# Attention: one exponential over three PSUM banks in place of one over two and one over the third

### What does this kernel compute?

```python
scores = jnp.einsum('bhqd,bhkd->bhqk', q, k) / jnp.sqrt(jnp.float32(HD))
scores = scores - slopes[None, :, None, None] * positions[None, None, None, :]
causal = jnp.tril(jnp.ones((s, s), dtype=bool))
scores = jnp.where(causal[None, None, :, :], scores, FORESIGHT)
attn = jax.nn.softmax(scores, axis=-1)
out = jnp.einsum('bhqk,bhkd->bhqd', attn, v)
```

### What does the change do?

`exps` issues one activation over the three banks, once both parts of the unit's scores are done, and adds 2 to the semaphore at its end. All waits on that semaphore keep their values.

```diff
+        exp_banks = banks[:, 2:5, :].rearrange("p a c -> p (a c)")
...
             def exps(n, r):
-                for half, bank, lo, w in ((0, exp_bank0, 0, HU * S), (1, exp_bank1, HU * S, HU * P)):
-                    act.wait_ge(st_done, 2 * n + half + 1)
-                    if not half:
-                        wait_from_1(act, av_done, n - 1)
-                    act.activation(probs[r][:, lo:lo + w], bank, ACT.Exp).then_inc(exp_done, 1)
+                act.wait_ge(st_done, 2 * n + 2)
+                wait_from_1(act, av_done, n - 1)
+                act.activation(probs[r][:], exp_banks, ACT.Exp).then_inc(exp_done, 2)
```

### What did one profiled run look like?

The page is one execution under the profiler, slowest core; times in us unless marked ns, Lnnn a source line. Parts: engine busy times, 40 slices in busy tenths (PEclk is TensorE's granted clock), DMA queues, the critical chain, the costliest instruction groups (busy, mean ns, idle before and its releaser), DMA issues.

```text
span 338.7 us, 6280 instructions
## 1 busy us (share of the span) xinstructions
PE 303.9 (90%) x2206; PEld 243.0 (72%) x2221; DVE 229.6 (68%) x529; ACT 146.7 (43%) x297; POOL 167.0 (49%) x248
## 2 busy tenths in 40 slices
PE   6988898989999999978679999999999999999930
PEld 3764775656667676666468888889888888888820
DVE  3558456787787878737686468495766859676574
ACT  2732154645555456557334354533445353252410
POOL 4940033955544454574064272654727175584822
PEclk9989579999999999999899999999999999999985
DMA  6668692321203030000325004050411405041111
GB/s 183 219 195 281 225 311 28 92 60 38 85 14 99 6 93 7 2 5 2 105 83 174 15 32 157 3 187 0 147 43 44 145 4 187 0 156 65 33 31 31
DMA packets 27524, 30.38 MB, mean 90 GB/s; under 512 B 3010, under 2 KB 18982, under 8 KB 27494
## 3 DMA queue, kind: packets, MB, share of 16 engines
q1 hardware_dynamic: 26996, 29.75, 27.7%
q10 hardware_dynamic: 498, 0.23, 0.3%
HBM read 22.27 MB, written 7.50 MB: 88 GB/s over the span
## 4 chain that ended last, share of the span: by engine, by line
PE 61%; DVE 10%; SPq 10%; issue 8%; DMA 4%; ACT 3%; POOL 3%; POOLq 0%; ACTq 0%; DVEq 0%
PE banks L1230 22%; PE banks L1275 12%; PE banks L1160 5%; PE banks L1187 4%; PE banks L1169 3%; SPq L419 3%; PE banks L1158 3%; POOL silu_w L581 2%; PE banks L1213 2%; PE banks L1173 2%; PE banks L1191 2%; DVE m_neg L807 2%; SPq L394 1%; DMA qk_rows<-qk_parts 1%; PE banks L1225 1%
## 5 line engine op out<-in xcount | busy, mean ns | idle before, releaser
L1230 PE MATMUL banks<-f_hi,up_gate 128*128 128x512 f32 x256 | 97.3, 420 | 1.0 <-DVE hid_w L990 0.5
L807 DVE TENSOR_REDUCE m_neg<-banks 128x2 f32<-128x512 f32 (+1 forms) x96 | 64.6, 687 | 30.3 <-PE banks L1160 29.4
L581 POOL TENSOR_TENSOR silu_w<-silu,wb_sb 128x512 f32<-128x512 f32 x48 | 62.4, 1314 | 23.2 <-ACT silu L722 17.0
L631 ACT ACTIVATE probs<-banks 128x1024 f32<-128x1024 f32 x64 | 48.4, 808 | 35.1 <-PE banks L1169 34.9
L722 ACT ACTIVATE silu<-banks,gate_b 128x512 f32<-128x512 f32 x64 | 43.5, 684 | 42.9 <-PE banks L1230 27.6
L990 DVE SCALAR_TENSOR_TENSOR hid_w<-banks,b_cols,silu_w 128x512 f32<-128x512 f32 x48 | 35.8, 746 | 36.9 <-POOL silu_w L581 34.0
L1230 PEld LDWEIGHTS banks<-f_hi,up_gate 128*128 128x128 f32 x256 | 48.9, 191 | 10.8 <-DVE hid_w L990 1.8
L1275 PEld LDWEIGHTS banks<-down_w,hid_w 128*128 128x128 f32 x384 | 50.1, 191 | 4.6 <-DVE hid_w L990 0.7
L1275 PE MATMUL banks<-down_w,hid_w 128*128 128x128 f32 x384 | 50.5, 275 | 0.5 <-DVE hid_w L990 0.5
L1230 PE MATMUL banks<-f_lo,up_gate 128*128 128x512 f32 x128 | 50.6, 395 | 0.0
L1160 PE MATMUL banks<-k_st,q_st 104*128 104x512 f32 x96 | 48.2, 540 | 2.2 <-issue 2.2
(11 more groups left out here) (160 smaller groups left out, 482.3 us busy)
## 6 DMA issues: line engine op xcount, KB each, us to landing
wb_sb<-w_rows SPq DMA_DIRECT2D x48, 256.0 KB, 4.4
q_st<-qk_rows SPq DMA_DIRECT2D x8, 384.0 KB
k_st<-qk_rows SPq DMA_DIRECT2D x32, 96.0 KB
x_sb<-in_L_attn_x_dram SPq DMA_DIRECT2D x4, 256.0 KB, 4.0
qk_rows<-qk_parts SPq DMA_DIRECT2D x2, 512.0 KB, 3.0
qk_rows<-qk_parts SPq DMA_DIRECT2D x1, 1024.0 KB, 4.5
qk_rows<-xb_sb SPq DMA_DIRECT2D x1, 1024.0 KB, 4.6
qk_rows<-x SPq DMA_DIRECT2D x1, 1024.0 KB, 6.5
```

The lines of the kernel that those rows point to most:

```text
L581: pool.tensor_tensor(silu_w[e % 2][:], silu[e % 2][:], wb_sb[s % 2][:, e, :], ALU.mult).then_inc(silu_w_done, 1)
L631: act.activation(probs[r][:, lo:lo + w], bank, ACT.Exp).then_inc(exp_done, 1)
L807: dve.tensor_reduce(dst, max_bank[k % 2].rearrange("p (h k) -> p h k", h=heads), AX.X, ALU.max, negate=True).then_inc(max_done, 1)
L1230: last = pe.matmul(bank, w, f[s % NF][:], start=(k == 0), stop=(k == 2))
```

### How fast was the old version?

| | before |
|---|---|
| median of the timed runs | 341.93 us |
| the profiled execution | 340.48 us |
| its span | 338.7 us |
| TensorE matmuls busy | 303.9 us (90%) |
| VectorE busy | 229.6 us (68%) |
| ScalarE busy | 146.7 us (43%) |
| GpSimd busy | 167.0 us (49%) |
| TensorE matmuls busy, 115 to 135 us | 19.60 of 20 us, granted clock 1.00 |
| ScalarE busy, 115 to 135 us | 10.85 of 20 us |
| exponentials, line 631 | 48.4 us in 64 instructions |
| line 1158 matmuls (maxima), idle ahead of them | 1.8 us, of it 1.6 us for VectorE |
| line 1158 weight loads, idle ahead of them | 20.1 us |

### What happened to the run time?

New time over old: 1.0397, so slower.

With the single exponential the kernel takes 355.3 us (median of 4 runs, 354.72 to 355.73), against 341.68 us before (4 runs, 340.68 to 342.71). The ratio is 1.0397, with a 95% interval from 1.0362 to 1.0433: 13.6 us slower.

The account below looks back on a forecast made before the run. TensorE was taken to set attention's pace, with the release of ScalarE's readers deciding. 8 x (0.8 + 0.83) = 13 us, less about 1 us, gave 342 + 12 = 354 us, range 349.5 to 357.5 us.

Parts of the forecast that it names:

- The fixed cost saved: On ScalarE, one exponential over 1536 columns takes about 1.46 us against 1.51 us for the pair, 0.05 us less.
- The step from unit 0 to unit 1: In attention, unit 1's scores enter the freed banks 0.8 us later, idle time for TensorE on the path once per batch.
- The product of unit 3: In attention, the second half of unit 3's product waits for GpSimd's second causal select, 0.83 us later once per batch.
- The 1 us taken off for VectorE catching up: In attention, VectorE catches up during the new waits, so TensorE's 1.6 us of waits for it shrink, less about 1 us.
- The expert stage keeps its length: In the feed-forward rounds behind attention, the time stays the same; 0 us added.
- The way to no change: Weight-loader gaps of 20.1 us ahead of the maxima, and VectorE's lead, absorb all new waits: about 341 us; within 0.5%: chance 0.04.

### Why was the prediction right?

The prediction was 354 us, with a range from 349.5 to 357.5; 355.3 was measured.

**The main cause.** Attention works batch by batch, each in four units of four heads, 0 to 3; each unit's scores go through the exponential and are then multiplied with V. One instruction over three banks starts only when the third bank's scores are there, and releases its readers only at its end. The pair (one exponential over two banks, then one over the third) started about 0.4 us earlier (0.76 us after the first of its scores, now 1.20) and let go of the first two banks and the first 1024 columns of the exponentials 0.49 us before its own end. TensorE, which needs the banks for the next scores, and GpSimd, which sets the masked part to zero (the causal select), stand behind that release. Once per batch TensorE has too little else to do between the scores of unit 0 and those of unit 1, and once it waits for GpSimd's second select ahead of unit 3's product. A steady batch grew from 14.48 to 16.08 us. With the single exponential in unit 0 alone it was 15.37 us (347.53 us in all), in unit 3 alone 15.23 (347.74 us), in units 1 and 2 alone 14.49 (341.25 us): the cost stands in two of the four units. With the pair kept but its first half held back until all three banks were filled (the late start alone) a batch was 15.12 us (345.58 us in all), and with the pair kept but its readers released only at its end (the late release alone) 15.30 us (348.43 us): both pay, the release somewhat more.

The Trainium skill, page "PSUM — Partial Sum Buffer", section "PSUM bank collisions raise a hardware error", has as its rule to guard PSUM with semaphores by bank and quadrant. The trace before shows what a guard by bank was worth here: TensorE wrote into banks 2 and 3 from 119.12 us, while the pair's second exponential still read bank 4 until 119.47.

**The fixed cost saved.** The prediction said that 1536 columns take 1.46 us against 1.51 us for the pair and that this gains nothing on an engine with idle time. Measured: 1.45 us, and no gain in the run with units 1 and 2 alone. Right.

**The step from unit 0 to unit 1.** The prediction said that unit 1's scores come later by the exponential's later end: 0.8 us per batch; measured 0.88. Right, a little small. In its own rows the banks' readers end at 118.98 us and the next scores start at 119.12, a step of 0.14 us, for which the forecast had 0.08; the single exponential also started 0.08 us after its scores' end (106.94 to 107.02), not 0.04.

**The product of unit 3.** The prediction said that the second half of this product waits for GpSimd's second select and comes later by as much as the select: 0.83 us, measured 0.70. The select was later by 0.86 us, as said; but before the change the matmuls behind it had not waited for it to the last: they started at 130.27 us, 0.21 us after its end, behind TensorE's own first half of the product. The term took the weight load's start, which came 0.04 us after the select's end, for a sign that the wait was tight. That the two places together came out so close, 1.63 us per batch predicted and 1.60 measured, is partly luck: one term was too small and the other too large.

**The 1 us taken off for VectorE catching up.** The prediction let TensorE's 1.6 us of waits for VectorE ahead of the maxima matmuls shrink by about 1 us. They fell to 0.8 us, in one piece. In the second batch of the profile before, TensorE waited 0.85 us for VectorE ahead of a step of the row maxima, at 73.00 us; in the profile after, this wait is gone, and the batch grew only by 0.61 us. In the steady batches nothing was taken up.

**The expert stage keeps its length.** The prediction let nothing of the change reach the feed-forward rounds behind attention. This step left out TensorE's clock, and in the profiles it missed. In the profile before, TensorE stands idle for 0.81 us between units 0 and 1 of the last batch and for 0.87 us ahead of the last product, and the granted clock stays at 1.00 right behind both:

```profile
147.84 0.71 PE L1169 MATMUL banks<-q_st,k_st 112*128 112x256 f32 x4 [0.81 <-ACT probs L631]
...
157.75 0.64 PE L1187 MATMUL banks<-probs,v_st 128*32 128x256 f32 x8 [0.87 <-ACT o_t L638]
```

After the change these waits are 1.68 and 1.74 us, and behind each the clock falls to about 0.50, which is 1.2 of 2.4 GHz. The last batch has no row maxima of a next one to compute meanwhile, and its waits are longer than the 0.85 us of a steady batch between units 0 and 1. From the timeline of TensorE in the kernel after, the two places, and the same gate matmul at the lower and at the full clock:

```profile
156.76 1.17 PE L1168 MATMUL banks<-q_st,k_st 112*128 112x256 f32 x4 [1.68 <-ACT probs L630]
...
169.16 0.64 PE L1186 MATMUL banks<-probs,v_st 128*32 128x256 f32 x8 [1.74 <-POOL probs L515]
...
170.56 0.63 PE L1229 MATMUL banks<-f_lo,up_gate 128*128 128x512 f32 x1
...
177.29 0.40 PE L1229 MATMUL banks<-f_lo,up_gate 128*128 128x512 f32 x1
```

The slower matmuls behind the first wait cost 1.60 us. From the first gate matmul to the last transposes ahead of the projection it takes 7.59 us (170.17 to 177.76), against 4.51 us before (158.75 to 163.26): 3.1 us, most of the 3.7 us by which the stretch behind the last exponential grew. With the two exponentials put back in the last batch alone the kernel took 350.42 us (ratio 1.0235 in place of 1.0397), so that batch costs 3 to 8 us, more than the 1.6 us of the others.

In the two profiles the growth of the span, 14.7 us, can be parted: 4.7 us are the slower matmuls behind these two waits, and 2.1 us came back ahead of the first exponential, where the program is the same and the mean granted clock of the first 40 us was 0.92 against 0.88. What is left, 12.1 us, is about the 12 us forecast. That the clock also makes up the 1.6 us between the forecast and the measured growth of the median is likely and not shown. The clock falls at other places too, before and after the change. From the last exponential to the end it is 183.0 us in the profile before and 186.7 in the one after, but 184.8 us with the single exponential in units 1 and 2 alone and 186.3 with the pair in the last batch, though in both the clock held at 1.00 behind the last product; with unit 0 alone it is 181.3 us. So the 3.1 us are shown at that one place, and not that the stage as a whole is longer by them.

The Trainium skill, page "TensorE: Matmul & The Clock Gate", section "Part 1: The HAM clock gate (the 'warmup' mystery)", says that the array's clock has two levels, that the lower one is the default, and that activity lifts it. The trace agrees on the two levels and on the return: matmuls of one form take 0.63 us behind the wait and 0.40 us later, at granted clocks of 0.50 and 1.00, with TensorE busy all the time between (172 to 177 us).

**The way to no change**, which the prediction gave a small chance: the new waits vanish in the gaps ahead of the weight loads of the maxima. It did not come: this idle time went from 20.1 to 19.9 us, and the new waits came on top of it.

### What carries over to other kernels?

When two instructions are merged, count first what each of them released and when: the merged one starts with the last input of the two and lets go at the end of both, and each reader on the path pays the whole shift, less what it had free before (0.17 us in one of the two places here), while the fixed cost saved (0.06 us here) goes to an engine that may have had time to spare. Look for the places where the reader has no other work in between; here two units of four cost 13.6 us and the other two nothing, so a merge in those alone would have been free, but would also have gained nothing. Where TensorE's waits grow, look at its granted clock behind them too: a longer wait can be paid a second time in slower matmuls (3.1 us behind a wait of 1.74 us here).

### What did the runs show of the hardware?

The fall of the clock goes with the length of TensorE's idle stretch in the last batch. Between units 0 and 1 the idle stretch was 0.81 us in the kernel before, in those with the single exponential in unit 3 alone and in units 1 and 2 alone, and with the pair put back in the last batch; it was 1.21 us with the late start alone; in these the clock stayed at 1.00 right behind it. It was 1.30 us with the late release alone and 1.68 us with unit 0 alone and with the whole change; in these three it fell, with unit 0 alone only about 1 us behind the wait. Of the kernel with unit 0 alone, and of the one with unit 3 alone, whose wait ahead of the last product is 1.74 us, the stretches behind the wait, one fence each:

```profile
152.00:156.00 4.00, 2.37 (x16) 2.21 (x16) 0.00 (x0) 2.05 (x3) 2.02 (x5) 0.86 0.00 0
156.00:160.00 4.00, 4.00 (x36) 3.01 (x35) 1.22 (x4) 3.08 (x5) 1.71 (x6) 0.71 0.00 2
```

```profile
160.00:164.00 4.00, 2.65 (x21) 1.73 (x22) 2.85 (x13) 2.22 (x5) 2.25 (x5) 0.81 0.00 0
164.00:168.00 4.00, 4.00 (x17) 3.42 (x18) 0.55 (x2) 0.84 (x2) 0.00 (x0) 0.50 0.01 2
```

These are single profiles, and the waits ahead of the last product were not as clear: with 1.26 and 1.36 us (late start, late release) the clock held. So this shows a tendency and no bound.
